# Similarities three blocks ahead of the weighted sum instead of two, in an eight-core kernel of convolution and squared-similarity attention

## What was changed

The similarities of a block are issued three steps ahead of its direct sum instead of two; at step 0, those of blocks 0 to 3 stand ahead of the first sum. The fp32 weights P get a fourth slot. The halves Th and Tl of all turning slots become one tensor, and the input strips of the convolution, a tensor of their own before, become a view of its memory.

```diff
-AHEAD = 2
+AHEAD = 3
 TURN_LAG = 2
-R_SLOTS, P_SLOTS, H_SLOTS, TURN_SLOTS = 2, 3, 3, 4
+R_SLOTS, P_SLOTS, H_SLOTS, TURN_SLOTS = 2, 4, 3, 4
...
-        Th = [sb(f"Th{i}", [128, PCOLS], F16)[:] for i in range(TURN_SLOTS)]
-        Tl = [sb(f"Tl{i}", [128, PCOLS], F16)[:] for i in range(TURN_SLOTS)]
+        turned_parts = sb("turned_parts", [128, 2 * TURN_SLOTS, PCOLS], F16)
+        Th, Tl = ([turned_parts[:, 2 * i + part, :] for i in range(TURN_SLOTS)] for part in range(2))
...
-        strips = sb("strips", [128, HALVES, STRIP_ROWS, IMG])
+        strips = turned_parts[:].rearrange("p s n -> p (s n)")[:, 0:2 * HALVES * STRIP_ROWS * IMG].bitcast(F32).rearrange(
+            "p (h r w) -> p h r w", h=HALVES, w=IMG)
```

## The program it belongs to

```python
def attention(x, W):                     # layers 1 and 2, B=2, 4096 tokens, C=64
    t = einsum('bhwc,cd->bhwd', x, W).reshape(B, hw, C)
    xf = x.reshape(B, hw, C)
    xn = xf * rsqrt(maximum(sum(xf * xf, axis=-1, keepdims=True), 1e-12))
    sim = einsum('bic,bjc->bij', xn, xn)
    sim = power(relu(sim), 2.0)
    return einsum('bij,bjc->bic', sim, t).reshape(B, H, Wd, C)

x = x + conv3x3(gn(x))
x = x + attention(gn(x), W1)
x = x + attention(gn(x), W2)
x = x + mixer(gn(x))
```

## Where the time went without the edit

| what | value |
| --- | --- |
| time, median of 3 runs | 470.68 us (470.51 to 470.94) |
| time of the profiled execution | 470.25 us |
| span of the slowest core in it | 468.5 us |
| spans of the 8 cores | 465.3 to 468.5 us |
| TensorE busy | 424.1 us (91%) |
| VectorE busy | 338.4 us (72%) |
| ScalarE busy | 299.0 us (64%) |
| GpSimd busy | 29.4 us (6%) |
| mean granted TensorE clock, slowest core | 0.977 |

### Profiler output for the unedited kernel

One profiled execution on the slowest core, in us unless ns is written; L12 is line 12 of the kernel. 1 busy time (PEld: TensorE's weight loads), 2 busy tenths in 40 slices (PEclk: granted clock), 3 DMA queues, 4 the chain that ended last, 5 costly groups with the idle time before them and its releaser, 6 DMA issues.

```text
span 468.5 us, 5498 instructions; the slowest of 8 cores (465.3 to 468.5 us)
## 1 busy us (share of the span) xinstructions
PE 424.1 (91%) x2066; PEld 200.4 (43%) x2066; DVE 338.4 (72%) x367; ACT 299.0 (64%) x274; POOL 29.4 (6%) x38
## 2 busy tenths in 40 slices
PE   6989678899998899988998688999998899988996
PEld 5657223344443344433456223344443344433454
DVE  3866938788894688737977928788884688737975
ACT  1325947676777667766726947676777767776714
POOL 4204400000000000000004400000000000000001
PEclk9798989999999999999999979999999999999999
DMA  7500149999992999929900149999992999929910
GB/s 191 130 1 14 32 90 152 218 211 190 211 187 39 197 195 211 168 56 184 210 2 17 29 90 166 205 201 198 214 181 40 201 192 208 172 52 192 184 23 24
DMA packets 237882, 64.14 MB, mean 137 GB/s; under 512 B 234848, under 2 KB 236320, under 8 KB 237856
## 3 DMA queue, kind: packets, MB, share of 16 engines
q1 hardware_dynamic: 237856, 63.78, 75.3%
HBM read 3.74 MB, written 0.26 MB: 9 GB/s over the span
## 4 chain that ended last, share of the span: by engine, by line
PE 69%; DVE 17%; ACT 8%; DMA 2%; issue 2%; SPq 0%; ACTq 0%; DVEq 0%
PE PS L950 19%; PE PS L985 18%; PE PS L919 9%; PE PS L920 9%; DVE Pl L696 5%; PE PS L967 4%; ACT R L485 4%; ACT P L494 3%; DVE Ph L691 3%; DVE XR L666 2%; PE PS L788 2%; PE PS L861 2%; DMA X<-in_x_dram 1%; DVE XS L669 1%; DVE X L704 1%
## 5 line engine op out<-in xcount | busy, mean ns | idle before, releaser
L485 ACT ACTIVATE R<-PS 128x1024 f32<-128x1024 f32 x144 | 139.6, 1021 | 108.7 <-PE PS L920 108.4
L494 ACT ACTIVATE P<-R 128x2048 f32<-128x2048 f32 x72 | 137.5, 1912 | 0.0
L696 DVE TENSOR_TENSOR Pl<-P,Ph 128x2048 f16<-128x2048 f32 x56 | 128.3, 2292 | 1.9
L691 DVE CAST Ph<-P 128x2048 f16<-128x2048 f32 x56 | 68.7, 1226 | 84.5 <-ACT P L494 83.4
L919 PE MATMUL PS<-XS 128*128 128x512 f16 x288 | 110.0, 382 | 3.8 <-ACT XR L476 1.6
L950 PE MATMUL PS<-Ph,TS 128*128 128x512 f16 x224 | 87.0, 388 | 27.8 <-DVE Pl L696 27.6
L920 PE MATMUL PS<-XR,XS 128*128 128x512 f16 x288 | 109.7, 381 | 0.0
L950 PE MATMUL PS<-Pl,TS 128*128 128x512 f16 x224 | 86.8, 388 | 0.0
L985 PE MATMUL PS<-Th,TS 128*128 128x512 f16 x224 | 84.9, 379 | 0.1
L985 PE MATMUL PS<-Tl,TS 128*128 128x512 f16 x224 | 84.9, 379 | 0.0
L704 DVE SCALAR_TENSOR_TENSOR X<-PS,y_unscale,X 64x512 f32<-64x512 f32 x80 | 60.0, 751 | 12.4 <-PE PS L985 6.4
(11 more groups left out here) (123 smaller groups left out, 223.0 us busy)
## 6 DMA issues: line engine op xcount, KB each, us to landing
strips<-in_strips_dram SPq DMA_DIRECT2D x3, 512.0 KB, 6.4
X<-in_x_dram SPq DMA_DIRECT2D x4, 256.0 KB, 6.8
Th<-Ph SPq DMA_TRANSPOSE x56, 4.6
Tl<-Pl SPq DMA_TRANSPOSE x56, 4.7
strips<-in_strips_dram SPq DMA_DIRECT2D x1, 640.0 KB, 8.7
XS<-XR SPq DMA_DIRECT2D x8, 64.0 KB, 1.9
XR<-XS SPq DMA_DIRECT2D x8, 64.0 KB, 1.9
out_dram<-X SPq DMA_DIRECT2D x4, 64.0 KB, 1.9
```

The source lines that it names most:

```text
L485: nc.scalar.activation(Rr[at % R_SLOTS][:, e * 2 * BANK:(e + 1) * 2 * BANK], PS[:, bank:bank + 2, :].rearrange("p z n -> p (z n)"), ACT.Re ...
L494: nc.scalar.activation(Pp[at % P_SLOTS], Rr[at % R_SLOTS], ACT.Square).then_inc(sq_done, 1)
L691: nc.vector.tensor_copy(Ph[n % H_SLOTS], Pp[at % P_SLOTS]).then_inc(ph_done, 1)
L696: nc.vector.tensor_tensor(Pl[n % H_SLOTS], Pp[at % P_SLOTS], Ph[n % H_SLOTS], ALU.subtract).then_inc(pl_ready, 1)
```

## Expected

TensorE was taken as the limit in most of each layer, blocks every 5.18 us. Savings of 6.4 and 6 us a layer, 24.8 us in all, gave 445.9; with a microsecond for remaining waits, 447 us, range 443 to 454.

## On the chip

The kernel now needs 5.6% less time.

The changed kernel takes 444.6 us (442.7 to 444.98, 4 runs) against 470.72 us before: a ratio of 0.9437, 95% interval 0.9409 to 0.9465, or 26 us less. In some executions of the kernel before, timed again for the experiments, the cores of one die ran at a lower granted clock (one took 503.75 us); every ratio leaves such executions out, so it can differ a little from the quotient of two medians.

The account below looks back on a forecast made before the run.

Parts of the forecast that it names:

- The bound and the place: Most of each layer: TensorE limits, nothing saved; the change acts only in its 27.6 us of waits for the weights' low half.
- The fourth slot of fp32 weights lets ScalarE run on: In ScalarE's work on later blocks: the extra weights slot is what lets it continue; no separate size given.
- The start of a layer: At each layer's start: sum 5 starts at 78.7 instead of 83.4, 1.7 us of similarities already done; 6.4 us a layer.
- the stretch at half clock behind the wait: After the long wait at a layer's start: eight products took 3.31 us instead of 1.73; part counted within the 6.4 us.
- Behind the diagonal pairs: Behind each pair of diagonal blocks, two places a layer: waits of 3.0 us go entirely, 6 us a layer.
- The sum: Whole kernel: 12.4 us a layer, 24.8 us in all, giving 445.9; a microsecond off for waits that stay.
- The way to a slower time: In TensorE's in-order queue: similarities block ready sums, transposes come late, the 27.6 us stay; 474 us, chance 0.03 slower.
- The moved strips cost nothing: In the convolution's input strips: dead before the first turned part lands, so their move costs nothing.

## Looking back

### Why the prediction was right, and which of its steps missed

**The bound and the place: right.** The prediction said that TensorE is the limit where blocks follow every 5.18 us, and that the change acts only where TensorE waits for the low half of the weights, 27.6 us in both layers. With the lead at three these waits are 4.2 us and the time fell from 470.72 to 444.6 us. This is the main cause: the longer lead puts the next block's similarities in front of the sum that TensorE waits for, so ScalarE and VectorE work on later blocks during that wait. At a layer's start relu of block 4 began at 59.55 us instead of 65.74. Setting the lead to three with no other edit gave 444.43 us; keeping the other edits with the lead at two gave 471.11 us.

The Trainium skill, page "PSUM — Partial Sum Buffer", section "Engine vs sequencer instructions", states that matmuls start and complete in program order. By that rule, the trace agrees: before, similarities that needed nothing from the sum stood behind it and ran only after a wait of 5.1 us.

**The fourth slot of fp32 weights lets ScalarE run on: wrong.** With the lead at three and still three slots the kernel took 444.43 us, the whole gain, and ScalarE's idle time ahead of its squares was 0.0 us. With three slots a square of block s needs the weights of block s - 3 to be used, and that has happened each time ScalarE comes to it; the slot is spare. That it would be needed was read from the diff and not traced through the queues.

**The start of a layer, forecast at 6.4 us: the mechanism right, the size off.** The sum of block 5 was forecast at 78.7 us, 17.5 us behind the sum of block 1, and began at 80.09 on the slowest core, against 83.42 before: 3.3 us earlier, with 1.7 us of similarities done ahead, and 0.3 us of it an earlier beginning of the stage, so 4.8 us. The second layer, reckoned the same way (22.97 us from the one sum to the other before, 19.21 after), won 5.5 us. The step that failed is that the stretch at half clock behind the wait, counted as won, would be gone. The wait shrank from 5.1 to 2.1 us, but on this core the granted clock still fell in both layers (0.74 on average from 58 to 64 us), and the eight products of the sum took 3.4 us (60.94 to 64.31) instead of 1.73. Over all cores of the changed kernel, the distance between the two sums is 19.2 us where the clock fell and 17.5 us, as forecast, where it did not. With seven throwaway products (1.7 us) inside the wait it is 17.5 us on all eight cores in both layers, and the kernel takes 441.83 us.

**Behind the diagonal pairs, 3.0 us at each of four places: right, and slightly too small.** From the last diagonal sum of the first pair (at 146.30 us before, 142.66 after) to the next turned sum (160.24 and 153.27) the kernel before took 13.9 us and the changed one 10.6 us. The 3.3 us are the two waits, 3.0 us together, and about 0.2 us at each of them: products last 0.38 us and follow each other every 0.22 us, and a product behind a wait overlaps with none before it, so that such a sum takes 1.90 us instead of 1.73.

**The sum.** 24.8 us were forecast, less one for waits that stay; 26 us came. The one wait that stays at each start is 2.1 us long. Three ahead in the first six steps of each layer alone saves 2.56% (459.06 us), three ahead in the rest alone 3.04% (456.74 us), and the whole 5.63%. The saving of the rest, 14.3 us of 471, is more than the 12 us forecast for it: four places at 3.3 us, and a wait of 0.4 us toward the end of each layer that the forecast left out, make 14.0. The start gave 11.9 us in the run that has it alone, against 2 x 6.4 forecast. One part came out smaller and the other larger than forecast, and that the total came so near is in part their cancelling.

**The way to a slower time: did not happen.** Similarities in front of ready sums do wait for relu, as feared, 4.5 us over both layers, and delay the ready sum of block 0; but the sum of block 1 behind it is held by VectorE anyway and starts at 60.9 us against 61.2. Transposes take 4.9 and 4.8 us to land instead of 4.6 and 4.7, and the idle time of TensorE before its turned sums is 0.0 us. The moved strips cost nothing, as forecast: with them and the fourth slot but the lead at two the kernel took 471.11 us, without them 470.96.

### What to carry to other kernels

When an engine that executes in program order waits for a chain that it feeds itself, look at what stands behind the waiting instruction: if it needs nothing from it and starts the next chain, moving it forward fills the wait, here 27.6 us down to 4.2. Look for such places where the steady filler work is missing (the start of a stage, blocks without a turned sum), since in the steady stretch blocks follow every 5.18 us with either lead. Before giving storage to a longer lead, follow the slots: here a fourth buffer was spare, and the line that is worth checking is the idle time ahead of the instruction that writes it.

### What the runs showed of the hardware

A wait of 2.1 us, in a stretch where TensorE had waited 1.9 us some six microseconds earlier, was enough for the granted clock to fall to its lower level of 1.2 GHz on some cores and not on others in the same execution. In the window from 58 to 64 us it was 0.72 to 0.74 on cores 0, 1, 2 and 4 and 1.00 on cores 3, 5, 6 and 7. Where it fell, the stretch from the sum of block 1 to that of block 5 took 1.7 us longer (19.2 us against 17.5). The three cores whose clock fell at neither layer's start had spans of 437.3 to 439.9 us, and the four where it fell at both 439.3 to 443.1 us; the ranges overlap, so not all of the difference is the clock's. As the metric is the slowest of eight cores, such a wait costs most of its price even if half of the cores escape it: seven products of ones in the wait, which kept all eight at 1.00 there, took 2.6 to 2.8 us off the median, where two stretches at 1.7 us make 3.4.

In the rows of core 1 of the changed kernel, products of 512 columns follow each other every 0.43 us at the low level and every 0.22 us at the high one. The Trainium skill, page "TensorE: Matmul & The Clock Gate", section "Wait — 56ns, not 53.3ns?", has 426.7 and 215.7 ns for the same spacing; the trace agrees.
